# A token norm between two stages of a four-layer network, moved into the loop over images of the attention before it

## What was changed

Attention's block takes the norm over. For each image, after the addition to x_tok, VectorE sums and centres its two tiles, ScalarE squares them, VectorE sums the squares and scales, and GpSimd takes the power, multiplies, and makes the two half-precision parts beside each other in a free part of w16. The block after it turns the 32 tiles of 128 by 128 half-precision values, copies four banks into x16, and prepares the weights as before. The loops of VectorE and ScalarE spell out their first two rounds instead of one. In the first norm of the kernel the selector's load counts on the semaphore of the other weights.

```diff
+        xs_at = B * 8 * P
+        xs_halves = w16[:, :, :].rearrange("p a n -> p (a n)")[:, xs_at:xs_at + NT * 2 * C].rearrange(
+            "p (t c) -> p t c", t=NT)
...
+        def turned_tokens(F):
+
+            n0 = norms[0]
+            norms[0] += 1
+            X16 = 0
+
+            def take(copy, n):
+                copy(x16[:, n * 8 * P:(n + 1) * 8 * P], ps[:, X16 + n, :].bitcast(F16))
+
+            with nc.Block() as block:
+                @block.sync
+                def _(sp):
+                    prepare_experts(F, sp=sp)
+
+                @block.tensor
+                def _(pe):
+                    for t in range(NT):
+                        last = nc.tensor.transpose(ps[:, X16 + t // 8, :].bitcast(F16)[:, t % 8 * P:(t % 8 + 1) * P],
+                                                   xs_halves[:, t, :], idn16[:, :])
+                        if t % 8 == 7:
+                            last.then_inc(s_turned, 2)
+
+                @block.scalar
+                def _(act):
+                    for n in (0, 2):
+                        act.wait_ge(s_turned, GROUPS * n0 + 2 * n + 2)
+                        take(nc.scalar.copy, n)
+                    prepare_experts(F, act=act)
+
+                @block.vector
+                def _(dve):
+                    for n in (1, 3):
+                        dve.wait_ge(s_turned, GROUPS * n0 + 2 * n + 2)
+                        take(nc.vector.tensor_copy, n)
+                    prepare_experts(F, dve=dve)
...
+            room = flat[:, QK_T + NT * 2 * C:].bitcast(F32)
+            centred = xs_halves.bitcast(F32)
+            tok_sq = room[:, 0:4 * C].rearrange("p (q t c) -> p q t c", q=2, t=2)
+            scaled = room[:, 4 * C:6 * C].rearrange("p (t c) -> p t c", t=2)
...
+            O_CENTRE, O_SQUARE, O_VARIANCE = 22, 23, 26
+            norm0 = 2 * norms[0]
+
+            def stream(eng, step, first=1):
 
                 last = B // 2 - 1
-                for k in range(start, STEP):
-                    step(0, k)
-                with eng.Fori(1, last) as i:
+                for i in range(first):
+                    for k in range(STEP):
+                        step(i, k)
...
+                        if (b := image(k, i, O_SQUARE)) is not None:
+                            act.wait_ge(s_centred, b + (norm0 + 1))
+                            if not isinstance(b, int) or b >= 2:
+                                act.wait_ge(tokens_summed, b * 2 - 2)
+                            nc.scalar.activation(tok_sq[:, (k - O_SQUARE) // UPI % 2, :, :],
+                                                 centred[:, bass.ds(b * 2, 2), :], ACT.Square).then_inc(s_squared, 1)
+
+                    stream(act, step, first=2)
+
+                @block.gpsimd
+                def _(pool):
+                    c = pool_chain.on(pool)
+                    for b in range(B):
+                        tiles = slice(2 * b, 2 * b + 2)
+                        pool.wait_ge(s_var, norm0 + b + 1)
+                        c.link(nc.gpsimd.tensor_tensor(st[:, 3, tiles], st[:, 2, tiles],
+                                                       neg_half[:, :].broadcast_to((P, 2)), ALU.pow))
+                        c.link(nc.gpsimd.tensor_tensor(scaled, centred[:, tiles, :],
+                                                       st[:, 3, tiles].unsqueeze(2).broadcast_to((P, 2, C)), ALU.mult))
+                        c.link(nc.gpsimd.tensor_copy(xs_halves[:, tiles, 0:C], scaled))
+                        c.link(nc.gpsimd.tensor_tensor(xs_halves[:, tiles, C:2 * C], scaled, xs_halves[:, tiles, 0:C],
+                                                       ALU.subtract))
...
+                        if (b := image(k, i, O_CENTRE)) is not None:
+                            tiles = bass.ds(b * 2, 2)
+                            dve.wait_ge(out_added, b + 1)
+                            nc.vector.tensor_reduce(st[:, 0, tiles], x_tok[:, tiles, :], AX.X, ALU.add,
+                                                    negate=True).then_inc(tokens_summed, 1)
+                            dve.wait_ge(tokens_summed, b * 2 + 1)
+                            nc.vector.scalar_tensor_tensor(
+                                centred[:, tiles, :], st[:, 0, tiles].unsqueeze(2).broadcast_to((P, 2, C)), 1.0 / C,
+                                x_tok[:, tiles, :], ALU.mult, ALU.add).then_inc(s_centred, 1)
+                        if (b := image(k, i, O_VARIANCE)) is not None:
+                            tiles = bass.ds(b * 2, 2)
+                            dve.wait_ge(s_squared, b + (norm0 + 1))
+                            nc.vector.tensor_reduce(st[:, 1, tiles], tok_sq[:, (k - O_VARIANCE) // UPI % 2, :, :],
+                                                    AX.X, ALU.add).then_inc(tokens_summed, 1)
+                            dve.wait_ge(tokens_summed, b * 2 + 2)
+                            nc.vector.tensor_scalar(st[:, 2, tiles], st[:, 1, tiles], TOKEN_SCALE ** -2 / C,
+                                                    1e-5 * TOKEN_SCALE ** -2, ALU.mult, ALU.add).then_inc(s_var, 1)
...
-                        sp.dma_start(sel32, selector_d).then_inc(sel_loaded, 16)
+                        load(sp, "f", sel32, selector_d)
...
-                            act.wait_ge(sel_loaded, 16)
+                            act.wait_ge(loaded["f"], want["f"])
...
         stage(attention)
-        norm_stage(1e-5, stacked=True, prepare=F1)
+        turned_tokens(F1)
```

More of the change, by code:

```diff
@@ L150, in metaformer @@
         b_ps, b_act, b_dram = (sem(f"bias_{n}") for n in ("ps", "act", "dram"))
-        sel_loaded = sem("selector_loaded")
         bias_cuts = [(0, BANK), (BANK, REL * REL)]
@@ L196, in metaformer @@
         s_high = sem("norm_high")
+        tokens_summed = sem("norm_tokens_summed")
         highs = [0]
@@ L1949, in _ @@
                     stream(step)
+        xs_at = B * 8 * P
[30 more added lines that the diff above has]
+                    prepare_experts(F, dve=dve)
+            at["chunks"] += len(chunks_of(F))
+            at["cast"] += 1
         def attention():
@@ L2224, in attention @@
             O_COPY = 16
-            def stream(eng, step, start=0):
+            O_CENTRE, O_SQUARE, O_VARIANCE = 22, 23, 26
+            norm0 = 2 * norms[0]
+            def stream(eng, step, first=1):
                 last = B // 2 - 1
-                for k in range(start, STEP):
-                    step(0, k)
-                with eng.Fori(1, last) as i:
+                for i in range(first):
+                    for k in range(STEP):
+                        step(i, k)
+                with eng.Fori(first, last) as i:
                     for k in range(STEP):
@@ L2345, in step @@
                             nc.scalar.copy(o_ch[0:C, :], o_turned((k - O_COPY) // UPI % 2)).then_inc(ot_copied, 1)
-                    stream(act, step)
+                        if (b := image(k, i, O_SQUARE)) is not None:
[18 more added lines that the diff above has]
+                                                       ALU.subtract))
                 @block.vector
@@ L2384, in step @@
                             nc.vector.tensor_tensor(xb, xb, o_out((k - O_ADD) // UPI % 2), ALU.add).then_inc(out_added, 1)
-                    stream(dve, step)
+                        if (b := image(k, i, O_CENTRE)) is not None:
[15 more added lines that the diff above has]
+                                                    1e-5 * TOKEN_SCALE ** -2, ALU.mult, ALU.add).then_inc(s_var, 1)
+                    stream(dve, step, first=2)
         image_o_ps, image_o_copied, image_ot_ps, image_added = (
```

## The computation

```python
def _layernorm(x, axis=-1, eps=1e-05):
    m = jnp.mean(x, axis=axis, keepdims=True)
    v = jnp.var(x, axis=axis, keepdims=True)
    return (x - m) / jnp.sqrt(v + eps)
...
attn = attn + bias[None]
attn = jax.nn.softmax(attn, axis=-1)
out = jnp.einsum('bhnm,bhmd->bhnd', attn, v).transpose(0, 2, 1, 3).reshape(b, N, c)
```

## Where the time went without the edit

| | before |
|---|---|
| time, median of 3 (lowest to highest) | 1068.62 us (1065.13 to 1074.66) |
| the profiled execution: its time, its span | 1065.93 us, 1064.1 us |
| PE busy | 846.7 us, 80% |
| DVE busy | 705.4 us, 66% |
| ACT busy | 630.2 us, 59% |
| POOL busy | 303.7 us, 29% |
| four slices of 26.6 us from 532 us on (attention's loop, then the norm): PE, tenths | 8, 8, 8, 4 |

### Profiler output for the unedited kernel

How to read it: one execution, slowest core, us unless ns; L and a number is a source line. 1 busy time by engine, 2 the same in 40 slices (tenths; PEclk the granted TensorE clock), 3 DMA queues, 4 the chain that set the end, 5 groups by cost and what they waited for, 6 DMA issues and landing times. The chain is left out here.

```text
span 1064.1 us, 21119 instructions
## 1 busy us (share of the span) xinstructions
PE 846.7 (80%) x6814; PEld 571.6 (54%) x6814; DVE 705.4 (66%) x1796; ACT 630.2 (59%) x1289; POOL 303.7 (29%) x337
## 2 busy tenths in 40 slices
PE   4892379999999437689888848995859999958497
PEld 2772249999998326466666634443533444425232
DVE  7796776644444268688888867887775545446775
ACT  4662135544444336788888836885847777746353
POOL 3155137777777342200000020111230101025100
PEclk9896599999999766599999968998988999979699
DMA  4001733300100201011111000001000000000000
GB/s 134 2 1 37 104 84 93 91 21 22 26 23 18 87 13 40 11 42 60 39 59 39 30 20 1 1 1 48 13 1 1 1 0 0 1 22 1 2 1 39
DMA packets 25272, 32.71 MB, mean 31 GB/s; under 512 B 11582, under 2 KB 14665, under 8 KB 24814
## 3 DMA queue, kind: packets, MB, share of 16 engines
q1 hardware_dynamic: 20206, 27.50, 9.1%
q0 software_dynamic: 4992, 4.22, 1.6%
HBM read 19.31 MB, written 4.91 MB: 23 GB/s over the span
## 5 line engine op out<-in xcount | busy, mean ns | idle before, releaser
L1822 DVE SCALAR_TENSOR_TENSOR routed_hid_stage<-ps,routed_act_stage 128x512 f32<-128x512 f32 (+1 forms) x117 | 70.4, 603 | 100.1 <-ACT routed_act_stage L1595 98.8
L1595 ACT ACTIVATE routed_act_stage<-ps 128x512 f32<-128x512 f32 x117 | 69.9, 598 | 86.3 <-PE ps L1907 85.2
L1917 PE MATMUL ps<-w_sb,routed_hid_stage 128*128 x936 | 117.9, 269 | 0.0
L1907 PE MATMUL ps<-routed_x_stage,w_sb 128*128 128x256 f16 x858 | 114.5, 275 | 2.4 <-ACT routed_x_stage L1603 1.9
L1145 ACT ACTIVATE hid_stage<-ps,b_col_sb 128x512 f32<-128x512 f32 x192 | 116.1, 696 | 0.1
L1917 PEld LDWEIGHTS ps<-w_sb,routed_hid_stage 128*128 128x128 f32 x936 | 114.0, 192 | 1.5
L412 POOL TENSOR_TENSOR st_sb<-st_sb,neg_half_sb 128x4 f32 (+1 forms) x32 | 37.5, 1173 | 249.8 <-DVE st_sb L407 249.8
L1651 POOL DMA_INDIRECT routed_got_stage<-expert_rows,take_stage x78 | 82.5, 1058 | 61.7 <-DVE give_stage L1793 38.2
L1096 PE MATMUL ps<-x_sb,w_sb 128*128 (+1 forms) x384 | 97.1, 398 | 2.3 <-ACT hid_stage L1145 2.3
L1110 PE MATMUL ps<-hid_stage,w_sb 128*64 128x512 f32 x384 | 93.5, 605 | 1.3 <-DVE gated_stage L1177 1.3
L1907 PEld LDWEIGHTS ps<-routed_x_stage,w_sb 128*128 x858 | 83.8, 103 | 11.3 <-issue 3.0
(11 more groups left out here) (393 smaller groups left out, 1781.0 us busy)
## 6 DMA issues: line engine op xcount, KB each, us to landing
w_stage_sb<-f_w SPq DMA_DIRECT2D x32, 176.0 KB
x_sb<-w_sb SPq DMA_DIRECT2D x16, 256.0 KB, 2.4
rt_sb<-vals_stage SPq DMA_DIRECT2D x16, 256.0 KB, 2.3
rel_bias_sb<-bias_bands SPq DMA_DIRECT2D x16, 128.0 KB
w_stage_sb<-f_w SPq DMA_DIRECT2D x14, 128.0 KB, 3.0
w_sb<-f_w SPq DMA_DIRECT2D x1, 1536.0 KB
routed_got_stage<-expert_rows,take_stage POOLq DMA_INDIRECT x78, 2.4
expert_out<-routed_rows_stage,give_stage POOLq DMA_INDIRECT x78, 2.2
```

The source lines that it names most:

```text
L1595: nc.scalar.activation(act_h[:, n, :], ps[:, H1 + (q + n) % 2, :], ACT.Silu, scale=UNSCALE).then_inc(h_act, 1)
L1822: last = nc.vector.scalar_tensor_tensor(hid[:, q % 2, n, 0:full], ps[:, H3 + (q + n) % 2, 0:full], UNSCALE, act_h[:, n, 0:full], ALU.mult, ...
L1907: last = nc.tensor.matmul(o, w16[:, part, bass.ds(col, P)], xb[:, q % 2, :], start=(part == 0), stop=(part == 1))
L1917: last = nc.tensor.matmul(ps[:, Y + q % 2, h * C:(h + 1) * C], hid[:, q % 2, n, a * BLK + h * P:a * BLK + (h + 1) * P], w2[:, bass.ds(e * ...
```

## Expected

The prediction took the 19.3 us serial token norm to lie wholly on the path to the end; 7.5 us saved there, less 2.5 us charged in the loop, made 5 us less: 1063.5 us, range 1054 to 1073.

## Measured

The kernel now needs 0.87% less time.

The changed kernel takes 1059.42 us (median of 13 runs, 1053.34 to 1063.9) where the kernel before takes 1067.81 us (13 runs, 1062.94 to 1074.66): 8.4 us less. The ratio is 0.9913, with a 95% interval of 0.9891 to 0.9935. The profiled execution of the changed kernel took 1053.41 us, with a span of 1051.5 us. Busy time over the whole span, part 1 of the page of the changed kernel, is the first fence. VectorE's 705.4 us became 707.8 and GpSimd's 303.7 became 326.6: the work moved, and did not shrink. The thirteen executions of the changed kernel lie in two groups, five from 1053.3 to 1055.7 us with a mean granted clock of 0.895 to 0.898 and eight from 1059.4 to 1063.9 us with 0.888 to 0.894; the profiled one is of the first group.

The account below looks back on a forecast made before the run.

Parts of the forecast that it names:

- the stretch: From the last image's addition to the router's first product: 19.3 us of serial token norm comes to about 12, 7.5 saved.
- the loop: Attention loop, 11.03 us per image: VectorE's four new operations, about 1.1 us, mostly absorbed; charged 0.15 per image, 2.5 in all.
- The tail of VectorE and ScalarE: After the last image's addition: two sums, centring, square and small scaling, at most 0.29 us each, about 1.7 with hand-overs.
- GpSimd's four steps: In the last image's tail, after the scaling: put at 3 us, from 2.9 us for one power of 16 columns.
- The last copy of a bank: In the block after attention: 32 turns at 0.12 us, four bank copies at 1.0 us, the last ending near 5 us.
- The weight split: In the block after attention, behind the last bank copy: adds about 1.5 us.
- the two block changes: Between last addition and router: two changes of block at 0.3 us each.
- The reason given: Attention loop: VectorE idles 0.85 and 0.67 us per image for scores, and the new steps stand just before those gaps.
- The strongest way to the other side: Loop hands on all of VectorE's 1.1 us, or GpSimd slows VectorE as much: 17.6 us less 7.5, time 1079 us.
- the other half of the same sentence: Attention loop: GpSimd's steps slow VectorE's by as much as 1.1 us per image, also giving 1079 us.

## Looking back

### Why the prediction was right, and where its sizes were off

The forecast was 1063.5 us, 5 us less than before, in a range of 1054 to 1073, and most likely within 1% of before; measured are 1059.42 us, at a ratio of 0.9913. Its two terms, the stretch and the loop, both came out better than forecast.

**The main cause is that the norm's arithmetic left a stretch in which nothing else ran.** From attention's last addition to the router the kernel before spends 19.3 us, the changed one 10.5 us, and the loop that took the work over is 0.2 us longer over fifteen images. The difference, 8.5 us, accounts for the 8.4 us by which the medians differ (1067.81 to 1059.42 us); the interval of their ratio leaves 6.9 to 11.6 us, so that the two agree to 0.1 us is chance. Other kernels repeat the stretch: 19.4 us with the old norm and only the selector's load changed, 10.6 us with the moved norm at earlier slots.

**It is the move that pays, the half-precision parts only on top of it.** With the norm moved and the turn left in full precision the kernel took 1062.16 us and the stretch 12.4 us; with the norm left in its serial place and only the turn made half-precision, 1069.09 us and 20.0 us, no gain. The parts add 1.9 us on top of the move, since GpSimd makes them while attention runs.

**The stretch: right in kind, 1.3 us too small in size.** The forecast was a stretch of 12 us, 7.5 us saved. The tail of VectorE and ScalarE was put at 1.7 us and took 1.5. GpSimd's four steps were put at 3 us, from a power of 16 columns that took 2.9 us; the power of two columns took 0.70 us and all four steps 2.0 us. The last copy of a bank was put near 5 us after the block began and ended after 4.3 us: the turns took 3.6 us where 3.8 had been assumed, and the last copy is VectorE's and took 0.69 us where ScalarE's 1.0 us had been assumed. The weight split (1.5 us forecast) and the two block changes (0.6) took 1.7 and 0.8 us.

**The loop: right that it absorbs the work, and 2.3 us too careful.** The forecast charged 0.15 us per image, 2.5 us in all; the loop lost 0.2 us. That is the larger part of the difference between the forecast gain of 5 us and the measured 8.4; the stretch's 1.3 us is the rest. The reason given held: the new steps stand a unit and a copy ahead of the place where VectorE would wait for scores. As the traces read, the image's period is set by a chain that goes back and forth between VectorE and TensorE: units and the copy of turned probabilities on VectorE, then turns, products and the next scores on TensorE. While TensorE does its part, VectorE works ahead through two units and a copy and then idles, 0.67 and 0.85 us per image in the kernel before. The steps fill these gaps, VectorE's busy share of the loop rises from 85 to 95% (119.68 and 132.49 of 140 us), and the period stays at 11.0 us. There was luck in the margin: VectorE's four operations had been put at 1.1 us per image with their waits, the two pairs lengthen its round by 1.49 us, and 1.52 us had been idle. Nothing is left for a second such change.

**The strongest way to the other side exists, at other slots.** It was said that if the loop handed on all of VectorE's new work the time would be 1079 us. With the same steps two slots earlier, ahead of the copy that TensorE waits for, the kernel took 1084.93 us, 25.5 us more than with the steps where the change has them: TensorE's two waits per image grew from 0.58 and 0.63 us to 1.53 and 1.30, the period from 11.0 to 12.6 us, while VectorE kept its idle 0.67 and 0.84 us. An idle share isn't slack by itself; the idle time has to lie behind the place where the work is put.

**GpSimd did not slow VectorE.** That was the other half of the same sentence. GpSimd was busy 21.9 of 140 us in the loop, and VectorE's operation on the scores has a mean of 420 and 421 ns there, against 419 and 420 before; its copy of turned probabilities has 686 ns, and 685 before. In one image the four score operations that began beside GpSimd's steps (526.67 to 528.73 us) took 0.42 us each, like the others, and the copy among them 0.69. The Trainium skill, in the page "SBUF — State Buffer", section "Who interferes with whom", says that a VectorE instruction with at most one input in SBUF, outside its two-port modes, doesn't contend with GpSimd. The operation on the scores takes one input from PSUM and one from SBUF, and its mean agrees with that; the centring, which has two inputs in SBUF, did not run beside GpSimd's steps in the image that was read, so what it would suffer is not shown.

**What the medians don't need.** The profiled executions differ by 12.6 us, 4 us more than the medians. They differ by 3.2 us ahead of attention and by 1.0 us behind the router, in code that the moved norm doesn't touch. Part of this goes with TensorE's granted clock: from 30 to 40 us it was 0.94 in the changed kernel's execution and 0.65 in the other, which is 2.1 us behind at 100 us, and behind the router eight products took 2.34 us at 1.00 and 3.33 us in a stretch with 0.58. The change also moves one load, the selector's, to another semaphore. With that load changed alone the kernel took 1067.48 us, ratio 0.9987 (0.997 to 1.0005), its clock from 30 to 40 us was 0.66, and it was 0.1 us ahead at 100 us; in no trace did the operation that waits for the load stand idle. The times don't exclude a gain of up to 3 us from the load, but the stretch and the loop account for the medians without it.

### What to carry to other kernels

A serial stage between two loops is worth moving into the loop before it if the engines idle there at a known place: read which wait ends last in one period, and put the new steps behind the result that the other engine waits for and ahead of the own engine's idle time. Here the same instructions lengthened the loop by 0.2 us at one set of slots and by 24 us two slots earlier (3.4 of them in two images with a lower clock). A cheaper form of the data, such as half-precision parts, pays when another engine makes it out of the way; made on the path, its cast and subtraction cost what it saves.

### What the runs showed of the hardware that was not expected

GpSimd's power grows with its columns: 0.70 us for 128x2, 1.01 to 1.34 us (means of three groups elsewhere in the changed kernel) for 128x4, 2.9 us for 128x16 (5.77 us for two).

A step that needs the result just ahead of it on the same engine costs more than its own time: the sum and the centring, 0.28 and 0.29 us, lengthened VectorE's round by 0.71 us in one slot, and by 1.0 us (0.2 to 1.2 us) right behind the addition whose result they read.

In the kernel with the earlier slots TensorE's granted clock fell twice in the midst of the loop, to means of 0.88 over 14 us and 0.77 over 15 us (1.00 is the upper of its two levels, 2.4 GHz; a mean below it holds time at 1.2 GHz), and eight turns that take 1.09 us at full clock took 1.88 us. TensorE had waited 1.59 us just ahead of them; yet other images of the same loop, with waits of 1.53 to 1.60 us at the same place, kept a clock of 1.00. In the changed kernel, whose waits are at most 0.6 us, the clock stayed at 1.00 over the 140 us of the loop that were read.
